# Four output-projection tiles of the tail moved into the attention's last slots of a four-stage transformer kernel

### What is the reference?

```python
def bitlinear(x, w):
    xq = _act_quant(_rmsnorm(x))
    wq = _weight_quant(w)
    return jnp.einsum('bsd,ed->bse', xq, wq)

def _L1_attn_ref(x, wq, wk, wv, wo):
    q, k, v = ...                       # bitlinear, split into 16 heads
    scores = jnp.einsum('bshd,bstd->bsht', q, k) / Dh ** 0.5
    attn = jax.nn.softmax(scores, axis=-1)
    ctx = jnp.einsum('bsht,bstd->bshd', attn, v)
    ctx = jnp.swapaxes(ctx, 1, 2).reshape(B, S, D)
    return bitlinear(ctx, wo)

def _L1_ffn_ref(x, U1, V1, b1, U2, V2, b2):
    P = jnp.einsum('bsd,dr->bsr', x, U1)
    H = jax.nn.gelu(jnp.einsum('bsr,rf->bsf', P, V1) + b1)
    Q = jnp.einsum('bsf,fr->bsr', H, U2)
    return jnp.einsum('bsr,rd->bsd', Q, V2) + b2

x = x + _layernorm(_L1_attn_ref(_layernorm(x), wq, wk, wv, wo))
x = x + _layernorm(_L1_ffn_ref(_layernorm(x), U1, V1, b1, U2, V2, b2))
```

### Which lines change?

Tiles 0 to 3 of the output projection no longer run in the tail. They are measured, quantised and turned in the last window that has projections, and multiplied, normalised, added and turned in slots 129 to 148 of the attention, a tile every four slots, using banks and buffers that the projections have left. The feed-forward weights are loaded from slot 128 on. The tail then has 6 slots of negative `g` instead of 80, and tiles 4 to 8 start five slots apart from slot -6 on instead of eight; tile 9 and all later ones keep their slots. The diff, cut (the functions `head_close_small`, `head_stats` and `head_small` are the tail's, with other buffers):

```diff
-        self.psP = [ps("b_psP%d" % i, [128, 512], F32) for i in range(2)]
+        self.psPP = ps("b_psPP", [128, 1024], F32)
+        self.psP = [self.psPP[:, 512 * i:512 * (i + 1)] for i in range(2)]
         bank = ps("b_psX", [128, 512], F32)
-        self.psP.append(ps("b_psP2", [128, 512], F32))
+        self.psP.append(ps("b_psP2", [128, 512], F32)[:])
+        self.hpsT = self.psP[2].bitcast(BF16).rearrange("p (c t) -> p c t", c=8)
...
-    if kind == "turn":
+    if kind == "turn" and no < NT:
         E.wait_ge(s.q_take, NT + no + 1)
+    elif kind == "turn":
+        E.wait_ge(s.o_take, no - NT + 1)
...
+HEAD = 4
+HSLOT = 16 * NW + 1
+def head(u, d):
+    n, rest = divmod(u - HSLOT - d, 4)
+    return n if rest == 0 and 0 <= n < HEAD else None
+def head_measured(u):
+    for n in range(2 * HEAD):
+        if u == (16 * (NW - 1) + 4 + n if n < HEAD else 16 * (NW + 1) + n - HEAD):
+            return n
+    return None
+def head_quantise(E, m, s, n):
+    E.wait_ge(s.o_small, 1)
+    if n >= 2:
+        E.wait_ge(s.o_turn, n - 1)
+    else:
+        E.wait_ge(s.q_turn, 2 * NT)
+    E.activation(m.bzt[n % 2][:], m.ocs[n], AF.Identity, bias=m.cmagic[:],
+                 scale=m.osm[0][:, 6, n:n + 1]).then_inc(s.o_z, 1)
+def head_flip(E, m, s, n):
+    wait_bankx(E, s, ("turn", NT + n))
+    E.wait_ge(s.o_z, n + 1)
+    for c in range(8):
+        ins = E.transpose(m.bpsX[:, c, :], m.bzt[n % 2][:, 128 * c:128 * (c + 1)], m.idh[:])
+    ins.then_inc(s.o_turn, 1)
+def head_take(E, m, s, n):
+    if n == 0:
+        E.wait_ge(s.b_pp, 24 * (NW - 1))
+    E.tensor_scalar(m.bxqT[0][:, :, 128 * n:128 * (n + 1)], m.bpsX, -MAGIC, None,
+                    ALU.add)._wait_ge(s.o_turn, n + 1).then_inc(s.o_take, 1)
+def head_multiply(E, m, s, n, half):
+    if n == 0 and half == 0:
+        E.wait_ge(s.b_ev_v, 16 * NW)
+        E.wait_ge(s.b_ev_s, 16 * NW)
+        E.wait_ge(s.b_vev, 8 * NW)
+    if half == 0:
+        E.wait_ge(s.o_take, n + 1)
+        if n:
+            E.wait_ge(s.o_tl, n)
+    for c in range(8):
+        ins = E.matmul(m.psP[half], m.bxqT[0][:, c, 128 * n:128 * (n + 1)],
+                       m.tern["o"][:, c, 512 * half:512 * (half + 1)], start=(c == 0), stop=(c == 7))
+    ins.then_inc(s.o_mm, 1)
+def head_close(E, m, s, own, n, half):
+    ins = E.bn_stats(m.bbst[:, n, half, :], m.psP[half])._wait_ge(s.o_mm, 2 * n + half + 1)
+    if half:
+        ins.then_inc(*own.step())
+        E.bn_aggr(m.bmv[0][:, n, :], m.bbst[:, n])._wait_ge(*own.last()).then_inc(s.o_cl, 1)
...
+def head_leave(E, m, s, n):
+    v = m.bsm[0]
+    if n:
+        E.wait_ge(s.o_x3, n)
+    E.activation(m.otl, m.psPP[:], AF.Identity, bias=v[:, 4, n:n + 1], scale=v[:, 3, n:n + 1])._wait_ge(
+        s.o_pm, n + 1).then_inc(s.o_tl, 1)
+def head_residual(E, m, s, n):
+    x = m.fxs[n]
+    E.wait_ge(s.xio[n], fx_loaded(n))
+    E.tensor_tensor(x[:], m.otl, x[:], ALU.add)._wait_ge(s.o_tl, n + 1).then_inc(s.o_x3, 1)
...
+def head_norm(E, m, s, n):
+    v = m.bsm[0]
+    if n >= 2:
+        E.wait_ge(s.x_turn, NT + n - 1)
+    E.activation(m.bzt[n % 2][:].bitcast(BF16), m.fxs[n][:], AF.Identity, bias=v[:, 8, n:n + 1],
+                 scale=v[:, 7, n:n + 1])._wait_ge(s.x_small, NT + n + 1).then_inc(s.x_norm, 1)
+def head_turn(E, m, s, n):
+    if n:
+        E.wait_ge(s.x_take, NT + n)
+    E.wait_ge(s.x_norm, NT + n + 1)
+    for c in range(8):
+        ins = E.transpose(m.hpsT[:, c, :], m.bzt[n % 2][:, 128 * c:128 * (c + 1)].bitcast(BF16), m.ident[:])
+    ins.then_inc(s.x_turn, 1)
+def head_accept(E, m, s, n):
+    E.tensor_copy(m.bxqT[1][:, :, 128 * n:128 * (n + 1)], m.hpsT)._wait_ge(
+        s.x_turn, NT + n + 1).then_inc(s.x_take, 1)
...
-            for n in range(8):
+            for n in range(4):
                 tail_fetch_c(E, m, s, d, n)
+            for n in range(4):
+                tail_fetch_x(E, m, s, d, n)
+            for n in range(4, 8):
+                tail_fetch_c(E, m, s, d, n)
+        if u == 16 * NW:
+            E.wait_ge(s.o_z, 4)
+            for n in range(8, 12):
+                tail_fetch_c(E, m, s, d, n)
+            E.wait_ge(s.b_S, 16 * (NW - 1))
+            E.dma_start(out=m.b1[:], in_=d.b1[:]).then_inc(s.ld_const, 16)
+            E.dma_start(out=m.b2rep[:], in_=d.b2[:].broadcast_to([128, 1024])).then_inc(s.ld_const, 16)
...
-        if k == NW - 1 and i in (8, 10, 12, 14):
-            if i == 8:
+        n = head(u, 3)
+        if n is not None:
+            head_leave(E, m, s, n)
+        n = head(u, 6)
+        if n is not None:
+            head_norm(E, m, s, n)
+        n = head_measured(u)
+        if n is not None and n < HEAD:
+            if n == 0:
                 E.wait_ge(s.q_turn, 2 * NT - 1)
-            ctx_squares(E, m, s, (i - 8) // 2, m.bzt[0][:].bitcast(BF16))
+            ctx_squares(E, m, s, n, m.bzt[0][:].bitcast(BF16))
+        elif n is not None:
+            if n == HEAD:
+                E.wait_ge(s.o_mm, 2 * HEAD)
+            ctx_squares(E, m, s, n, m.bxqT[0][:, 0:2, :].rearrange("p c t -> p (c t)"))
+        if k == NW - 1 and 10 <= i < 14:
+            head_quantise(E, m, s, i - 10)
-        if k == NW - 1 and i in (8, 10, 12, 14):
-            ctx_maxima(E, m, s, (i - 8) // 2)
+        n = head(u, 7)
+        if n is not None:
+            head_accept(E, m, s, n)
+        n = head(u, 4)
+        if n is not None:
+            head_stats(E, m, s, own, n)
+        for half in range(2):
+            n = head(u, 1 + half)
+            if n is not None:
+                head_close(E, m, s, own, n, half)
+        n = head_measured(u)
+        if n is not None:
+            ctx_maxima(E, m, s, n)
+        if k == NW - 1 and 11 <= i < 15:
+            head_take(E, m, s, i - 11)
...
+        if k == NW - 1 and 11 <= i < 15:
+            head_flip(E, m, s, i - 11)
+        n = head(u, 7)
+        if n is not None:
+            head_turn(E, m, s, n)
+        for half in range(2):
+            n = head(u, half)
+            if n is not None:
+                head_multiply(E, m, s, n, half)
...
-        if k == NW - 1 and i == 14:
+        if k == NW - 1 and i == 8:
             ctx_scales(E, m, s, own, 0)
+        if u == 16 * NW:
+            E.wait_ge(s.b_S, 16 * (NW - 1))
+            E.wait_ge(s.b_pp, 24 * NW)
+            E.dma_start(out=m.u1[:], in_=d.u1.rearrange("(c p) n -> p c n", p=128)).then_inc(s.ld_low, 16)
+            for j in range(2):
+                E.dma_start(out=m.v1[:, :, 2048 * j:2048 * (j + 1)],
+                            in_=v1_r[:, :, 2048 * j:2048 * (j + 1)]).then_inc(s.ld_up, 16)
+                E.dma_start(out=m.u2[:, 16 * j:16 * (j + 1), :],
+                            in_=u2_r[:, 16 * j:16 * (j + 1), :]).then_inc(s.ld_rank, 16)
+            E.dma_start(out=m.v2[:], in_=d.v2.rearrange("(c p) f -> p c f", p=128)).then_inc(s.ld_rank, 16)
+        n = head(u, 4)
+        if n is not None:
+            head_small(E, m, s, own, n)
+        n = head(u, 3)
+        if n is not None:
+            head_residual(E, m, s, n)
+        n = head(u, 2)
+        if n is not None:
+            head_close_small(E, m, s, own, n)
+        if head_measured(u) == 2 * HEAD - 1:
+            ctx_scales(E, m, s, own, 1)
...
-TSLOTS = range(-80, 32 * NW + 48)
+TSLOTS = range(-6, 32 * NW + 48)
 FIRST, OUT = -51, 41
+BEGIN = {n: FIRST + 8 * n for n in range(9, NT)}
+BEGIN.update({4: -6, 5: -1, 6: 4, 7: 9, 8: 14})
+BEGUN = {g: n for n, g in BEGIN.items()}
+def begun(g, d):
+    return BEGUN.get(g - d)
...
+    early = {-6: 8, -4: 9}
+    for n in range(10, NT):
         if 32 * (n // 4 - 1) - 43 + 5 * (n % 4) == g:
             return n
-    return None
+    return early.get(g)
...
-    return [(k, i) for k in range(NW) for i in range(2) if 32 * (k - 1) + 26 + 2 * i == g]
+    return [(k, i) for k in range(NW) for i in range(2) if 32 * (k - 1) + 26 + (k == 1) + 2 * i == g]
...
-def target(m, n):
-    return m.psQ[:].rearrange("p c t -> p (c t)") if n in (1, 3) else m.fpsO[:]
 def attention_over(E, s):
     E.wait_ge(s.b_av, NQ)
     E.wait_ge(s.b_cx, NQ)
-    for t in range(NT - 2, NT):
-        E.wait_ge(s.c_out[t % 2], 16 * (t // 2) + 16)
 def tail_sync(E, m, s, d):
...
     attention_over(E, s)
-    E.wait_ge(s.o_max, 4)
-    for n in range(4):
-        fetch_x(n)
-    E.dma_start(out=m.b1[:], in_=d.b1[:]).then_inc(s.ld_const, 16)
-    E.dma_start(out=m.b2rep[:], in_=d.b2[:].broadcast_to([128, 1024])).then_inc(s.ld_const, 16)
+    E.wait_ge(s.x_turn, NT + HEAD)
+    E.wait_ge(s.o_ss, 2 * HEAD)
+    for n in range(4, 8):
+        tail_fetch_x(E, m, s, d, n)
     for g in TSLOTS:
...
-        n = due(g, FIRST + 20)
+        n = begun(g, 20)
         if n is not None and n + 4 < NT:
-            fetch_x(n + 4)
-        for n in range(4, NT - 4):
+            tail_fetch_x(E, m, s, d, n + 4)
...
-        n = due(g, FIRST + 16)
+        n = begun(g, 16)
         if n is not None:
             turn(n)
         for half in (1, 0):
-            n = due(g, FIRST + 6 + half)
```

(161 more changed lines are left out.)

### What did one profiled run look like?

One profiled execution on the slowest core, in us unless ns is written; L12 is line 12 of the kernel. 1 busy time (PEld: TensorE's weight loads), 2 busy tenths in 40 slices (PEclk: granted clock), 3 DMA queues, 4 the chain that ended last, 5 costly groups with the idle time before them and its releaser, 6 DMA issues.

```text
span 2458.4 us, 37244 instructions; the slowest of 8 cores (2438.6 to 2458.4 us)
## 1 busy us (share of the span) xinstructions
PE 2057.0 (84%) x11254; PEld 994.4 (40%) x11460; DVE 1861.4 (76%) x3184; ACT 1607.9 (65%) x2462; POOL 1099.6 (45%) x1440
## 2 busy tenths in 40 slices
PE   5787655599999999999988699999994598888885
PEld 2343223244444444444443245555553243333432
DVE  6677758999999999999886568888874546566553
ACT  4666477565656565656885558888885476666664
POOL 4676710255556565655547521211101445555544
PEclk8998878899999999999999899999995899999997
DMA  9787676110101020211456364554466712222111
GB/s 300 234 302 259 230 251 222 73 52 35 69 35 69 35 78 34 79 35 69 161 187 239 142 129 104 111 109 110 77 147 136 165 69 86 101 93 76 66 44 77
DMA packets 155724, 300.50 MB, mean 122 GB/s; under 512 B 77534, under 2 KB 83678, under 8 KB 155532
## 3 DMA queue, kind: packets, MB, share of 16 engines
q1 hardware_dynamic: 144504, 276.07, 36.5%
q10 hardware_dynamic: 5044, 16.79, 1.8%
q0 software_dynamic: 5984, 5.24, 1.6%
HBM read 227.29 MB, written 75.50 MB: 123 GB/s over the span
## 4 chain that ended last, share of the span: by engine, by line
PE 43%; DVE 26%; issue 9%; ACT 8%; POOL 7%; DMA 5%; SPq 2%; ACTq 0%; DVEq 0%; POOLq 0%
PE c_psH L1325 10%; PE c_psO L1359 8%; PE b_psP L1882 6%; PE f_psO L2287 3%; DVE c_cv L1184 2%; PE b_psP L1890 2%; DVE c_mnb L1198 2%; PE f_psH L2306 2%; PE f_psQ L2319 2%; PE a_psY L776 2%; DVE c_mxb L1197 2%; DMA a_stin<-c_w1t 1%; DVE c_cv L1186 1%; DVE b_sm L1531 1%; DVE b_mx L1815 1%
## 5 line engine op out<-in xcount | busy, mean ns | idle before, releaser
L1325 PE MATMUL c_psH<-c_xqT,c_w 128*128 128x512 bf16 x1964 | 489.9, 390 | 91.4 <-DVE c_cv L1186 85.0
L1325 PEld LDWEIGHTS c_psH<-c_xqT,c_w 128*128 128x128 fp8e4 x2048 | 198.8, 100 | 338.3 <-issue 128.3
L1084 ACT ACTIVATE c_cv<-c_psH,c_cw 128x512 f32<-128x512 f32 x256 | 175.1, 684 | 197.6 <-PE c_psH L1325 197.2
L1359 PE MATMUL c_psO<-c_w,c_h2b 128*128 128x512 fp8e4 x1024 | 244.4, 384 | 15.6 <-DVE c_h2b L1220 12.2
L1359 PE MATMUL c_psO<-c_w,c_h2a 128*128 128x512 fp8e4 x1024 | 244.2, 383 | 0.0
L2119 ACT ACTIVATE f_hs<-f_psH,f_b 128x512 bf16<-128x512 f32 x256 | 168.0, 684 | 114.9 <-PE f_psH L2306 114.7
L1184 DVE SCALAR_TENSOR_TENSOR c_cv<-c_psH,c_cw,c_cv 128x510 f32<-128x510 f32 x256 | 189.0, 738 | 63.5 <-ACT c_cv L1084 62.4
L1770 ACT ACTIVATE b_pr<-b_psS,b_nb,b_scl 128x128 bf16<-128x128 f32 x512 | 192.8, 468 | 66.2 <-DVE b_nb L1821 65.5
L1882 PE MATMUL b_psP<-b_xqT,c_w 128*128 128x512 bf16 x965 | 225.5, 379 | 5.6 <-DVE b_xqT L1667 2.0
L1186 DVE SCALAR_TENSOR_TENSOR c_cv<-c_psH,c_cw,c_cv 128x510 f32<-128x510 f32 x256 | 191.6, 748 | 9.1
L1100 ACT ACTIVATE c_ur<-c_uf,cmagic 128x512 f16<-128x512 f32 x256 | 179.5, 711 | 25.3 <-DVE c_h2b L1220 11.9
(11 more groups left out here) (308 smaller groups left out, 4448.2 us busy)
## 6 DMA issues: line engine op xcount, KB each, us to landing
c_h2b<-c_w2t SPq DMA_DIRECT2D x58, 512.0 KB, 6.4
c_xs<-x SPq DMA_DIRECT2D x52, 512.0 KB, 4.3
c_xr<-x SPq DMA_DIRECT2D x32, 512.0 KB, 3.3
x<-c_xr SPq DMA_DIRECT2D x32, 512.0 KB, 2.6
c_h2a<-x SPq DMA_DIRECT2D x8, 2048.0 KB, 10.6
b_ctx<-b_cx SPq DMA_DIRECT2D x32, 512.0 KB, 3.8
c_h2a<-b_ctx SPq DMA_DIRECT2D x32, 512.0 KB, 4.7
a_xs<-x SPq DMA_DIRECT2D x24, 512.0 KB, 7.1
```

What stands on the lines that cost most here:

```text
L1325: ins = E.matmul(h[:], m.w1[:, c, 128 * i:128 * (i + 1)], m.cxqT[k % 2][:, c, :], start=(c == 0), stop=(c == 7))
L1359: ins = E.matmul(o[:, 512 * half:512 * (half + 1)], m.h2[k % 2][:, c, 128 * t:128 * (t + 1)], m.w2[:, c, 512 * half:512 * (half + 1)], sta ...
```

### What were the times without the change?

| what | value |
|---|---|
| time, median of 3 runs | 2460.55 us (2460.37 to 2464.55) |
| the profiled execution's own time | 2459.9 us |
| span of its slowest core (core 2) | 2458.4 us (cores: 2438.6 to 2458.4) |
| busy TensorE / VectorE / ScalarE / GpSimd | 2057.0 (84%) / 1861.4 (76%) / 1607.9 (65%) / 1099.6 us (45%) |
| mean granted TensorE clock, core 2 | 0.942 |

### What was predicted before the run?

The prediction took a serial chain between the stages, not an engine, to bound the kernel there; 52 us gained by the first GELU less about 7 us in the first block gave net 45 us: 2416 us, range 2402 to 2434 us.

### What happened to the run time?

The edit hardly moved the run time (-0.49%).

| | before | after |
|---|---|---|
| time, median of 4 runs | 2462.55 us (2460.37 to 2464.65) | 2450.3 us (2448.85 to 2452.72) |
| ratio | 1 | 0.9951, 95% interval 0.9934 to 0.9969 |
| span of the slowest core | 2458.4 us | 2449.1 us |
| spans of all cores | 2438.6 to 2458.4 us | 2437.1 to 2449.1 us |

A forecast was written before the change was run, and what follows sets the result against it.

The forecast's parts named there:

- The gap behind the attention goes, down to a store, the low-rank product and the first chunk: Between attention's end and first GELU: 89.5 us gap shrinks to about 13 us; first GELU near 1915 instead of 1967.
- The last window with projections grows by about 4 us: Last window with projections, TensorE 92% busy: four turns and quantisations added there cost about 4 us.
- The weights take some 60 us and land just before they are needed: Weight load, started near 1847: needs about 60 us and should land just before the first GELU near 1915.
- The sixteen slots stretch from 28 to 41 us, and the last tile outlives them by 4: Slots 128 to 143: added ScalarE and VectorE passes stretch 28 us to about 41; fourth tile outlives attention by about 4.
- The crowded first block loses 7 us: First block: holds four to five tiles instead of three to four, five slots apart, and loses about 7 us.
- The sum: Whole kernel: 52 us gained up to the first GELU, about 7 us lost in the first block, net 45 us.
- The way named for a slower kernel: Half-clock TensorE, waits doubling stretched slots; loads contending with stores and crowded first block each lose 20 us: about 2470 us; slower 0.03.

### Why was the prediction wrong?

The main cause: moving the four tiles and the weight load did take some 75 us off the path behind the attention, as forecast, but the attention itself grew by 51 us where the forecast allowed 17. Of these 51 us, 24 are a wait for a store of attended values that was caught behind the loads put beside it, and 27 are the tiles' own work. The step that failed is the sum's treatment of the loads: it put what they do to the attention's own transfers at nothing, and named it only in the way to a slower kernel.

- *The gap behind the attention goes, down to a store, the low-rank product and the first chunk.* Right. From the last attended value to the first hidden product it was 83.6 us and is 8.4.
- *The last window with projections grows by about 4 us.* Right: from the first to the last product of the values' projection it is 3.9 us more in the median of the cores, 3.5 of them in the last window.
- *The weights take some 60 us and land just before they are needed.* Right in the sum (the last of them was issued at 1850 and landed 50 us later, ahead of the first hidden product at 1941), and this is the step that failed all the same: the load was priced by when it lands, and not by what else uses the DMA engines meanwhile. With the weights loading, SyncE needed 16.69 us to issue four tile fetches; a store behind them was issued 19 us after its values were written and took 23.2 us to land instead of 4.0. There are two buffers for attended values, so VectorE waited 28 us, and no engine worked for 20. With the weights loaded nineteen slots later the same fetches were issued in 2.60 us and the attention's stretch fell from 86.5 to 62.1 us; with SyncE's six loads (the four fetches and two constants) later instead, it fell to 68.4 us; with both later it was 62.9 us. The loss therefore needs the weight load; the order on SyncE's queue makes it four times as long (24 us against 6).
- The Trainium skill, page "DMA: Bandwidth & Descriptors", section "Queues, rings and completion order", says that each of the 16 DMA engines takes turns between the queues that have work, a packet at a time, and takes one queue's work in the order of its ring. The runs fit this: moving the work of either queue away shortened the attention's stretch (from 86.5 to 68.4 and 62.1 us); that the turns go by packets, none of them shows. By that rule the store's landing is a matter of what stands ahead of it in its own queue, at the share that the other queue leaves.
- *The sixteen slots stretch from 28 to 41 us, and the last tile outlives them by 4.* Mis-sized: with no load beside it the attention's stretch grew by 27 us, not 17. The forecast added up passes on ScalarE and VectorE. The chain that ended last runs instead through a loop of TensorE, VectorE and ScalarE: a tile's products wait until ScalarE has emptied the banks of the tile before, the attention's small products wait behind them, and ScalarE's exponentials, which stand ahead of the next emptying, wait for those. Putting the emptying ahead of the slot's exponentials took 4 us off; putting the second turns two slots later took nothing off. In the loop TensorE ran part of the time at half clock: eight products took 3.57 us instead of 1.89, some 7 us more for the three later tiles together. How much of the 10 us beyond the forecast is the loop and how much the clock stays open, since no run held one of them still.
- *The crowded first block loses 7 us.* Mis-sized, and only in part for the reason given. The block lost 10.8 us. Of these, 6.1 us were an order in GpSimd's program: the scales of the next tiles stood ahead of tile 4's addition and held it for 6 us. With the scales computed four slots later, and five tiles as close as ever, the first block still took 61.1 us instead of the 56.4 of before. These 4.7 us may be the crowding; no run tested it. That the whole stretch came back to its old length (460.7 us, 461.2 before) is luck, since 5.2 us of the gain lie in later blocks.
- *The sum.* 3.9 + 50.8 + 10.8 us lost and 75.2 gained make 9.7 us; the measured medians differ by 12. The losses that the forecast's 45 us left out are 24 us of waiting for a store, 10 us of tile work and 4 us in the first block.
- The way named for a slower kernel (half clock in stretched slots, loads contending with the stores, a crowded first block) held the causes that came true, the crowding for 4.7 us at most; they were given too little weight in the likeliest case.

### What carries over to other kernels?

A load moved under a busy stage must be priced against that stage's own transfers: look for the stores and gathers whose landing frees a buffer there, how many buffers there are, and what will stand ahead of them in the same queue. Work put into slots that run in program order can cost more than it adds to one engine's busy time (27 us here for a sum of 17): follow the loop of waits through the engines, and the clock that TensorE is granted in it. And when tiles are moved closer, every helper's order beside them has to be read again: one block of small GpSimd operations in the wrong place cost 6 us here, almost the 7 us that all five closer tiles were feared to cost. Last, when an experiment brings a stretch back to its old length, look where in the stretch it gained: here nearly half of the gain lay where nothing had been lost.

### What did the runs show of the hardware?

The issue of a transfer on SyncE's queue is not always short. Four fetches of 512 KB took 2.60 us to issue with the weights elsewhere, and 16.69 us while they were loading (DMA share 1.1 to 1.3); a store whose values were written at 1849.8 was issued behind them and two constants at 1868.8. The Trainium skill, page "DMA: Bandwidth & Descriptors", section "Issuing engines are not separate DMA queues", calls the issue time usually small beside the transfer; here the first of the four issues alone took 11.29 us, where such fetches landed after 19.7 us (median of this stretch), and the measurement decides.
